# Holding back the loads of the spline weights and of the packed weights' rest

## The chip, the cores and the metric

The kernel runs on all 8 NeuronCores of one Trainium2 chip, one batch element per core; no core sends anything to another. The metric is the device time of the slowest core in microseconds, start to end. Lower is better.

## The reference

Each core has one batch element: `x` of 256 rows by 256, a context of 256 rows by 256, a mask. Everything is float32. Four blocks follow each other, each added to `x` with a gate `tanh(g)`:

```
x += tanh(g0) * attention(layernorm(x), ctx, mask)        # block A: one head
x += tanh(g0') * experts(layernorm(x))                    # block B: 4 experts, 256 -> 512 -> 256, gates by depth
x += tanh(g1) * kan(layernorm(q + attention(...)))        # block C: 8 heads, then a KAN layer:
                                                          #   silu(y) @ base.T + splines(y) @ (spline_w * scaler).T
x += tanh(g1') * (expert attention, then 16 experts)      # block D/F: top-2 of 8 heads, top-2 of 16 experts
```

In block C the spline weights (8 bases per input) are multiplied by a scaler before use, and the base weights are halved by the kernel, because it computes silu as half of (1 + tanh(y/2)) * y.

## The kernel before

The 256 rows of a core are two tiles of 128 rows (tile 0 and tile 1). Each engine has a list of steps written out by hand (`ORDER`), and carries them out strictly in that order; a step `up:3/1` is the step `up` with argument 3 for tile 1. Semaphores between the engines (`Signal`) say when a step's input is ready: `down_mm.at(t, k)` is raised by PE when the k-th `down` step of tile t is done, so `down_mm.at(0, 2)` stands for expert 1 of tile 0 and `down_mm.at(1, 1)` for expert 0 of tile 1.

All large weights are loaded by SyncE's (SP's) queue, in the order in which the code names them: the opening weights, small rows, parts of the packed weights, four units (one expert of block B each, `W1` and `W2`, 512 KB each), then `wq`, the scaler and the two halves of the spline weights (`scaler`, `SW`), two biases, the packed weights' rest (`load_packed("base", late_in)`), and units 4 to 7, which hold the 16 experts of block F. "The packed rest" is one transfer of 2711.5 KB: the base weights of the KAN layer and everything that blocks D and F keep in the packed tile. There are four unit slots, so `load_unit(4)` waits until expert 0 is done in both tiles, `load_unit(5)` until expert 1 is, and so on. An instruction that waits on SP holds back all that stands behind it on SP.

Around the change the orders are as follows (`...` leaves steps out).

```
PE   ... up:3/0 down:1/0 down:2/0 down:3/0 up:0/1 up:1/1 c_turn/0 down:0/1 c_query/0 b_columns/1 up:2/1
     c_scores:0/0 c_scores:1/0 up:3/1 b_bias/1 c_probs:0/0 c_scores:2/0 down:1/1 down:2/1 down:3/1 c_probs:1/0 ...
DVE  ... b_spread/1 spline_less:0 spline_upper:0 spline_less:1 spline_upper:1 c_scores:0/0 c_scores:1/0 ...
     c_scores:2/0 spline_less:2 spline_less:3 down:1/1 down:2/1 c_probs:0/0 down:3/1 c_stats/1 ...
ACT  ... up:2/1 c_scores:0/0 c_scores:1/0 halve_base c_scores:2/0 up:3/1 c_probs:1/0 c_scores:3/0 c_turn/1 ...
```

VectorE's `spline_less:0` (L1309) waits for the scaler and the first half of the spline weights, `spline_less:2` for the second half; `spline_upper` (L1314) and `spline_lower` (L1319) multiply by the scaler. ScalarE's `halve_base` (L997) waits for the packed rest (`late_in`). PE's `down(t, e)` waits for `hid_ready`, which ScalarE's `up(t, e)` (L956) raises, and for VectorE's earlier `down` (L1277). All of PE's matmuls of these steps go through one helper, L529.

Of the kernel before, what the change touches and what calls it, by code (L numbers as in the profile page):

```python
# [188 lines left out]
def build_program(nc, x_in, ctx_t, mask, opening, packed, rows, bias_q, bias_e, bias_o, bias_f, spline_w, spline_s,  # L189
                  units, out):  # L190
    with ExitStack() as ctx:
# [6 lines left out]
        def signal(name, engine, *raised_in):  # L198
            return Signal(sem(name), engine, raised_in)
# [170 lines left out]
        down_mm, down_added = signal("down_mm", "PE", "down"), signal("down_added", "DVE", "down")  # L370
# [37 lines left out]
        def window(g):  # L408

            return max(0, g * GROUP - MAXP), min(S, (g + 1) * GROUP + MAXP)  # L410

        def take_turns(engine, steps):
            for name, args, t in SCHEDULE[engine]:
                steps[name](*(args if t is None else (t, *args)))
# [3 lines left out]
        @block.sync  # L418
        def _(sp):
            def load_unit(u):  # L420
                if u >= SLOTS:
                    for t in range(T):
                        sp.wait_ge(*down_mm.at(t, u - SLOTS + 1))
                sp.dma_start(W1[u][:, :], units[u, :, 0:W1_COLS]).then_inc(w1_in[u], 16)
                sp.dma_start(W2[u][:, :], units[u, :, W1_COLS:W1_COLS + W2_COLS]).then_inc(w2_in[u], 16)

            def load_packed(name, arrived):
                lo, hi = CUTS[name]
                sp.dma_start(W[:, lo:hi], packed[:, lo:hi]).then_inc(arrived, 16)

            for k, arrived in enumerate((wk0_in, wq0_in)):
                for c in range(C):
                    sp.dma_start(FIRST[:, k, c, :], opening[k, c]).then_inc(arrived[c], 16)
            for c in range(C):
                sp.dma_start(FIRST[:, 2, c, :], opening[2, c]).then_inc(wv0_in, 16)
            sp.dma_start(ROW[:, :], rows.partition_broadcast(P)).then_inc(rows_in, 16)
            load_packed("wk", c_keys_in)
            load_packed("depth_gate", small_in)
            load_unit(0)
            sp.wait_ge(padding_zeroed, 1)  # L440
            sp.dma_start(BE[0:E0, :], bias_e).then_inc(expert_bias_in, 16)
            load_unit(1)
            load_unit(2)
            load_unit(3)
            load_packed("wq", wq_in)
            sp.dma_start(scaler[:, :, :], spline_s.rearrange("p (c o) -> p c o", c=C)).then_inc(spline_in[0], 16)
            for g in range(KGROUPS):
                sp.dma_start(SW[:, g * KGROUP:(g + 1) * KGROUP].rearrange("p k l c o -> p (k l c o)"), spline_w[g]
                             ).then_inc(spline_in[g], 16)
            sp.dma_start(BQ[0:EA, :], bias_q).then_inc(biases_in, 16)  # L450
            sp.dma_start(BO[0:EA, :], bias_o).then_inc(biases_in, 16)
            load_packed("base", late_in)
            for u in range(E0, UNITS):
                load_unit(u)

            def d_rel(t):
                sp.wait_ge(*rel_low.at(t, 1))
                sp.wait_ge(*rel_high.at(t, 1))
                sp.dma_start(rel_dram[t], RELR[t].rearrange("p r k -> p (r k)")).then_inc(rel_written[t], 16)

            def d_shear(t):
                sp.wait_ge(rel_written[t], 16)
                sp.wait_ge(*rel_filled.at(t, 1))
                for j in range(2):
                    g = 2 * t + j
                    lo, hi = window(g)
                    band = rel_dram[t]
                    first = band.offset + j * GROUP * RANKS * RP + lo - g * GROUP + RW // 2
                    shifted = bass.AP(band.tensor, first, [[RANKS * RP - 1, GROUP], [RP, RANKS], [1, hi - lo]])
                    sp.dma_start(BS[t][j * GROUP:(j + 1) * GROUP, :, lo:hi], shifted).then_inc(bias_in[t], 16)  # L470

            def finish(t):
                sp.wait_ge(*fd_added.at(t, len(DOWNS)))
                sp.dma_start(out[0, t * P:(t + 1) * P, :], OUT[:, t, :]).then_inc(stored, 16)

            take_turns("SP", {"d_rel": d_rel, "d_shear": d_shear, "finish": finish})
            sp.wait_ge(stored, 16 * T)
# [1087 lines left out]
```

## Time and profile before

| | before |
|---|---|
| median of 3 runs | 162.57 us (162.36 to 162.95) |
| the profiled execution | 162.11 us; span of its slowest core 160.4 us |
| spans of the 8 cores | 159.1 to 160.4 us |
| busy: PE / VectorE / ScalarE / GpSimd | 149.3 / 104.7 / 64.4 / 15.6 us |
| bytes moved by DMA | 18.19 MB, mean 113 GB/s |

The span runs from the first to the last instruction of a core; the run's own time has 1.7 us more around it. All times inside the span count from its start, on core 3, the slowest, where no other is named. PE is TensorE's matmuls, PEld its weight loads, DVE is VectorE, ACT ScalarE, POOL GpSimd, SPq the DMA instructions on SyncE's queue. A float32 matmul stands in the records as two.

### The profile page before, as it was taken

Reading aid. Unit: us, or ns where it says so; the run is one execution under the profiler, and the core shown is the slowest. Engines: PE = TensorE matmul, PEld = TensorE weight load, DVE = VectorE, ACT = ScalarE, POOL = GpSimd, SP = SyncE. Lnnn points to the kernel's source line nnn. Section 1 sums busy time; section 2 is a strip of 40 time slices with the busy share of each in tenths; the row PEclk is TensorE's granted clock in tenths of the full one; section 3 lists DMA queues with packets and bytes.
Section 4 is the critical chain, followed back from the end, with each engine's and each line's share of the span. In section 5 each row is a group of like instructions: output and inputs, shape, how many; then the busy total and the mean of one; then the engine's idle time right before and its main releaser. Section 6 shows DMA issues by size and latency. Waiting matters only on the chain.

```text
span 160.4 us, 2637 instructions; the slowest of 8 cores (159.1 to 160.4 us)
## 1 busy us (share of the span) xinstructions
PE 149.3 (93%) x884; PEld 122.6 (76%) x884; DVE 104.7 (65%) x326; ACT 64.4 (40%) x205; POOL 15.6 (10%) x28
## 2 busy tenths in 40 slices
PE   6989999999999988789999998999979999999991
PEld 6658899979978853457876786578858989998880
DVE  0073575126948596898779986778354585768994
ACT  3015133953555353895048003147136250482020
POOL 8120110001000010100110001000001051310000
PEclk9999999999999999999999999999999999999999
DMA  4999999999580599300000000111200011020001
GB/s 113 242 295 294 215 298 358 335 343 331 223 267 3 137 274 254 124 0 0 6 0 0 0 0 0 67 39 64 46 3 0 6 33 33 0 69 0 0 0 65
DMA packets 6436, 18.19 MB, mean 113 GB/s; under 512 B 772, under 2 KB 2968, under 8 KB 6040
## 3 DMA queue, kind: packets, MB, share of 16 engines
q1 hardware_dynamic: 5512, 16.73, 34.9%
q10 hardware_dynamic: 720, 0.79, 1.7%
q0 software_dynamic: 192, 0.52, 1.1%
q8 instruction: 7, 0.11, 0.3%
q14 instruction: 5, 0.04, 0.1%
HBM read 17.25 MB, written 0.79 MB: 112 GB/s over the span
## 4 chain that ended last, share of the span: by engine, by line
PE 77%; DMA 7%; ACT 6%; DVE 4%; issue 2%; ACTq 1%; DVEq 0%; SPq 0%; POOL 0%
PE psum L529 72%; DMA x_loaded<-in_x_in 4%; DMA room_late_tile<-rel_rows 2%; PE psum L554 2%; DMA rel_rows<-room_late_tile 2%; PE psum L689 1%; ACT room_late_tile L1048 1%; ACT room_probs_tile L978 1%; DVE probs_columns_tile L1293 1%; ACT room_late_tile L1011 1%; PE psum L788 1%; ACT probs_columns_tile L986 1%; ACT room_late_tile L1060 1%; PE psum L807 1%; ACTq L1074 1%
## 5 line engine op out<-in xcount | busy, mean ns | idle before, releaser
L529 PE MATMUL psum<-normed_columns_tile,w_slot 128*128 128x128 f32 x256 | 30.9, 276 | 0.0
L529 PEld LDWEIGHTS psum<-normed_columns_tile,w_slot 128*128 128x128 f32 x256 | 30.2, 192 | 0.8 <-issue 0.5
L529 PE MATMUL psum<-w_slot,hidden_columns_tile 128*128 128x256 f32 x128 | 29.7, 381 | 0.3 <-issue 0.2
L529 PEld LDWEIGHTS psum<-w_slot,hidden_columns_tile 128*128 128x128 f32 x128 | 23.4, 190 | 4.4 <-issue 1.7
L956 ACT ACTIVATE hidden_columns_tile<-psum,packed_weights 128x128 f32<-128x128 f32 x64 | 17.9, 378 | 12.7 <-PE psum L529 12.6
L500 POOL TENSOR_TENSOR rstd_tile<-rstd_tile,minus_half 128x1 f32<-128x1 f32 (+1 forms) x12 | 6.9, 577 | 98.5 <-DVE rstd_tile L1115 98.5
L1458 DVE SCALAR_TENSOR_TENSOR residual_rows_tile<-psum,gates_tile,residual_rows_tile 128x256 f32<-128x256 f32 x30 | 13.8, 481 | 2.5 <-PE psum L529 1.8
L529 PE MATMUL psum<-spline_weights,room_late_tile 128*128 128x256 f32 x64 | 14.4, 381 | 0.0
L529 PEld LDWEIGHTS psum<-spline_weights,room_late_tile 128*128 128x128 f32 x64 | 12.0, 190 | 2.2 <-issue 0.6
L529 PE MATMUL psum<-packed_weights,normed_columns_tile 128*128 128x512 f32 (+3 forms) x40 | 10.8, 398 | 0.1
L978 ACT ACTIVATE room_probs_tile<-psum,neg_max_tile 128x256 f32<-128x256 f32 x16 | 7.4, 470 | 5.8 <-DVE neg_max_tile L1286 5.8
L529 PE MATMUL psum<-packed_weights,room_late_tile 128*128 128x256 f32 (+1 forms) x40 | 9.3, 378 | 0.0
L1277 DVE SCALAR_TENSOR_TENSOR x_tile<-psum,gates_tile,x_tile 128x256 f32<-128x256 f32 x8 | 3.8, 478 | 7.6 <-PE psum L529 7.6
L529 PEld LDWEIGHTS psum<-packed_weights,normed_columns_tile 128*128 128x128 f32 x40 | 6.1, 190 | 3.0 <-issue 2.4
L529 PEld LDWEIGHTS psum<-packed_weights,room_late_tile 128*128 128x128 f32 x40 | 7.4, 190 | 1.0
L529 PE MATMUL psum<-ctx_columns,ident 128*128 128x256 f32 x32 | 8.0, 383 | 0.0
L529 PE MATMUL psum<-c_head_keys,query_columns_tile 128*128 128x512 f32 x16 | 7.9, 593 | 0.0
L1392 DVE COPY_PREDICATED room_late_tile<-one_hot_tile,psum 128x256 f32<-128x256 int32 x16 | 7.1, 443 | 0.9
L1286 DVE TENSOR_REDUCE neg_max_tile<-psum 128x2 f32<-128x512 f32 x8 | 5.5, 686 | 3.2 <-PE psum L529 3.2
L689 PEld LDWEIGHTS psum<-ident,room_probs_tile 128*128 128x128 f32 x32 | 3.6, 140 | 4.7 <-ACT room_probs_tile L978 4.2
L689 PE MATMUL psum<-ident,room_probs_tile 128*128 128x128 f32 x32 | 5.0, 279 | 2.2 <-ACT room_probs_tile L978 1.8
L529 PEld LDWEIGHTS psum<-ctx_columns,ident 128*128 128x128 f32 x32 | 5.8, 190 | 0.8 <-ACT probs_columns_tile L1053 0.2
(181 smaller groups left out, 224.2 us busy)
## 6 DMA issues: line engine op xcount, KB each, us to landing
w_slot<-in_units SPq DMA_DIRECT2D x16, 512.0 KB, 11.2
packed_weights<-in_packed SPq DMA_DIRECT2D x1, 2711.5 KB, 26.0
spline_weights<-in_spline_w SPq DMA_DIRECT2D x2, 1024.0 KB, 22.6
first_weights<-in_opening SPq DMA_DIRECT2D x6, 128.0 KB, 5.7
packed_weights<-in_packed SPq DMA_DIRECT2D x1, 512.0 KB, 8.7
rel_rows<-room_late_tile SPq DMA_DIRECT2D x2, 256.0 KB, 2.3
bias_rows<-in_rows SPq DMA_DIRECT2D x1, 328.5 KB, 8.2
ctx_columns<-in_ctx_t ACTq DMA_DIRECT2D x2, 128.0 KB, 3.7
```

The costliest lines, as they stand in the source:

```text
L500: nc.gpsimd.tensor_tensor(rstd[t][:, 0:n], rstd[t][:, 0:n], minus_half[:, 0:n], ALU.pow).then_inc(rstd_ready.sem, 1)
L529: return pe.matmul(o, a, b, start=start, stop=stop)
L554: last = pe.transpose(o, XN[t][:, c * P:(c + 1) * P], ident[:, :])
L689: last = pe.transpose(PS[t][:, 2, a:a + P], PC[t][j % 2][:, h, c * P:(c + 1) * P], ident[:, :])
L788: last = pe.transpose(PS[t][:, 1 + r, c * P:(c + 1) * P], BS[t][:, r, c * P:(c + 1) * P], ident[:, :])
L807: last = pe.transpose(PS[t][:, 1 + half, h * P:(h + 1) * P], EX[t][:, half * EH + h, :], ident[:, :])
L956: last = nc.scalar.activation(HID[t][n % 2][:, h, :], hidden(t, n)[:, h, :], ACT.Relu, bias=bias[:, h:h + 1])
L978: last = nc.scalar.activation(PC[t][j % 2][:, h, :], halves(t, j % 2)[:, h, :], ACT.Exp, bias=nmax[t][:, k:k + 1], accum_out=sums[t][:, k: ...
L1277: v.scalar_tensor_tensor(X[t][:, :], PS[t][:, 2 + e % 2, 0:256], gates[t][:, e:e + 1], X[t][:, :], ALU.mult, ALU.add).then_inc(down_added. ...
L1286: v.tensor_reduce(nmax[t][:, j * HEADS:(j + 1) * HEADS], halves(t, j % 2), AX_X, ALU.max, negate=True).then_inc(sc_max.sem, 1)
L1392: ins = v.copy_predicated(QS[t], OH[t][:, :, e:e + 1].bitcast(I32).broadcast_to((P, RANKS, HD)), PS[t][:, half, h * HD:(h + 1) * HD].rearr ...
L1458: ins = v.scalar_tensor_tensor(total, halves(t, 2 + n % 2)[:, h, :], gates[t][:, e:e + 1], QR[t][:, :], ALU.mult, ALU.add)
```

## The change

Two waits are put into SyncE's list. The first stands ahead of the scaler's load: SP waits until PE has done expert 1 of tile 0, and only then issues the scaler, the two halves of the spline weights and two small biases. The second stands ahead of the packed rest: SP waits until PE has done expert 0 of tile 1, then issues the packed rest and goes on to unit 4. The order of the loads and all computation stay as they are.

```diff
--- before.py
+++ after.py
@@ -443,12 +443,14 @@
             load_unit(2)
             load_unit(3)
             load_packed("wq", wq_in)
+            sp.wait_ge(*down_mm.at(0, 2))
             sp.dma_start(scaler[:, :, :], spline_s.rearrange("p (c o) -> p c o", c=C)).then_inc(spline_in[0], 16)
             for g in range(KGROUPS):
                 sp.dma_start(SW[:, g * KGROUP:(g + 1) * KGROUP].rearrange("p k l c o -> p (k l c o)"), spline_w[g]
                              ).then_inc(spline_in[g], 16)
             sp.dma_start(BQ[0:EA, :], bias_q).then_inc(biases_in, 16)
             sp.dma_start(BO[0:EA, :], bias_o).then_inc(biases_in, 16)
+            sp.wait_ge(*down_mm.at(1, 1))
             load_packed("base", late_in)
             for u in range(E0, UNITS):
                 load_unit(u)
```

## Rows read from the trace of the kernel before

**Rows 1.** The page: span, busy time by engine, chain that ended last by engine.
```profile
span 160.4 us, 2637 instructions; the slowest of 8 cores (159.1 to 160.4 us)
...
PE 149.3 (93%) x884; PEld 122.6 (76%) x884; DVE 104.7 (65%) x326; ACT 64.4 (40%) x205; POOL 15.6 (10%) x28
...
PE 77%; DMA 7%; ACT 6%; DVE 4%; issue 2%; ACTq 1%; DVEq 0%; SPq 0%; POOL 0%
```

**Rows 2.** The chain in order of time: start us, us, what.
```profile
33.06 0.20 issue
...
49.63 6.04 PE psum L529 x26
```

**Rows 3.** Timeline of SyncE's DMA queue: start us, us, engine, line, operation.
```profile
13.17 3.75 SPq L448 DMA_DIRECT2D spline_weights<-in_spline_w  x2
...
19.59 1.10 SPq L429 DMA_DIRECT2D packed_weights<-in_packed  x1
42.56 0.35 SPq L424 DMA_DIRECT2D w_slot<-in_units  x1
...
52.29 0.33 SPq L424 DMA_DIRECT2D w_slot<-in_units  x1
```

**Rows 4.** Issue to landing: both spline loads; packed rest; first half of unit 5.
```profile
DMA to landing us min/median/max: 21.9/22.6/23.2
...
DMA to landing us min/median/max: 26.0/26.0/26.0
...
DMA to landing us min/median/max: 5.1/5.1/5.1
```

**Rows 5.** Windows: us, busy us of each engine, PE clock, DMA share, GB/s.
```profile
30.00:34.00 4.00, 3.80 (x24) 3.20 (x24) 0.82 (x4) 3.93 (x14) 0.00 (x0) 1.00 1.07 361
...
36.00:40.00 4.00, 4.00 (x34) 3.90 (x33) 2.68 (x13) 1.14 (x5) 0.55 (x1) 1.00 1.03 339
...
60.00:64.00 4.00, 3.42 (x29) 1.73 (x27) 2.51 (x7) 1.53 (x5) 0.00 (x0) 1.00 0.94 248
```

**Rows 6.** Timeline of VectorE; in brackets the idle time before and its releaser.
```profile
41.34 0.68 DVE L1309 TENSOR_TENSOR spline_weights<-spline_weights 128x512 f32<-128x512 f32 x1
...
46.15 0.69 DVE L1286 TENSOR_REDUCE neg_max_tile<-psum 128x2 f32<-128x512 f32 x1 [1.94 <-PE psum L529]
...
51.13 1.28 DVE L1309 TENSOR_TENSOR spline_weights<-spline_weights 128x512 f32<-128x512 f32 x2
```

**Rows 7.** Timeline of ScalarE: halve_base, first of c_scores:2/0, up:3/1.
```profile
48.69 0.64 ACT L997 ACTIVATE packed_weights<-packed_weights 128x512 f32<-128x512 f32 x1
51.25 0.48 ACT L978 ACTIVATE room_probs_tile<-psum,neg_max_tile 128x256 f32<-128x256 f32 x1 [1.92 <-DVE neg_max_tile L1286]
...
52.25 1.14 ACT L956 ACTIVATE hidden_columns_tile<-psum,packed_weights 128x128 f32<-128x128 f32 x4
```

**Rows 8.** Timeline of PE: down:1/0; down:0/1; down:1/1 to 3/1; first of block F.
```profile
31.16 1.89 PE L529 MATMUL psum<-w_slot,hidden_columns_tile 128*128 128x256 f32 x8
...
40.57 1.89 PE L529 MATMUL psum<-w_slot,hidden_columns_tile 128*128 128x256 f32 x8
...
50.32 5.34 PE L529 MATMUL psum<-w_slot,hidden_columns_tile 128*128 128x256 f32 x24
...
122.99 2.03 PE L529 MATMUL psum<-normed_columns_tile,w_slot 128*128 128x128 f32 x16
```

**Rows 9.** Windows of half a microsecond, columns as in rows 5.
```profile
47.00:47.50 0.50, 0.50 (x7) 0.50 (x6) 0.49 (x1) 0.50 (x3) 0.00 (x0) 1.00 1.08 442
...
53.00:53.50 0.50, 0.50 (x4) 0.45 (x3) 0.00 (x0) 0.39 (x2) 0.00 (x0) 1.00 0.00 0
53.50:54.00 0.50, 0.50 (x5) 0.42 (x4) 0.00 (x0) 0.00 (x0) 0.00 (x0) 1.00 0.93 139
```

**Rows 10.** Core 6: PE's last matmuls, then windows after them, columns as before.
```profile
153.71 2.84 PE L529 MATMUL psum<-w_slot,hidden_columns_tile 128*128 128x256 f32 x11
...
158.00:159.00 1.00, 0.00 (x0) 0.00 (x0) 0.00 (x0) 0.00 (x0) 0.00 (x0) 0.85 0.79 262
159.00:160.00 1.00, 0.00 (x0) 0.00 (x0) 0.00 (x0) 0.00 (x0) 0.00 (x0) 0.50 0.00 0
```

## The prediction

> **What bounds the kernel now.** I read the page's busy line first: TensorE (PE) is busy in 93% of the span, the other engines in 65% or less [rows 1]. The page's chain of work that ended last gives PE 77% and all DMA 7%. So a load costs time only where an instruction on that chain waits for it. The chain of waits in order of time, from 40 to 59 us, shows that the stretch around the change is PE work almost without a break: nothing in it is a transfer [rows 2]. PE takes its steps in a fixed order, so in this stretch a delay of one PE step moves all that stands behind it.
>
> Next comes the DMA queue's own timeline (SP) [rows 3]. All the loads concerned are issued long before they are used: the two spline loads from 13.17 to 16.92 us, the scaler just ahead of them, the rest of the packed weights at 19.59. SP then waits until 42.56 for the two first experts, and issues unit 4. The times to landing [rows 4] say how deep the queue of transfers was: 21.9 us for the first half of the spline weights (landed at 35.1), 26.0 for the packed rest (landed at 45.6). The windows [rows 5] show the 16 DMA engines full in the stretches from 30 to 34 and 36 to 40 us, at 361 and 339 GB/s.
>
> Last, who needs what. VectorE first touches the spline weights at 41.34 (spline_less:0) and the second half at 51.13 [rows 6]. ScalarE scales the base weights (halve_base) at 48.69 [rows 7]. With the packed rest there at 45.6, that leaves 3.1 us to spare.
>
> **The change, part by part.** It adds two waits on SP; no transfer and no computation is added or removed.
>
> *First wait* (expert 1 of tile 0 done). That down step is the eight matmul records of 1.89 us from 31.16, so it ends at 33.05 [rows 8]. Behind the wait on SP stand the scaler, both spline loads and the two small biases. From the page's list of issues that is 256 + 1024 + 1024 + 12 KB = 2316 KB, or 2.37 MB. An idle queue starts to move bytes 1.2 us after an issue: unit 5 is issued at 52.29 and the windows show nothing until 53.5 [rows 3, 9]. At the 339 GB/s that the windows show for 36 to 40 us [rows 5], 2.37 MB take 7.0 us, so the engines are free again at 33.1 + 1.2 + 7.0 = 41.3 us. The scaler and the first half of the spline weights are 1280 KB = 1.31 MB, 3.9 us: landed at about 38.2, or 39.2 with 1 us for an uneven end (below). That is before the 41.34 at which VectorE asks. The bad end: at the 248 GB/s of 60 to 64 us [rows 5] and 1.8 us of overhead they land at 33.1 + 1.2 + 5.3 + 1.8 = 41.4. VectorE has a gap of 1.94 us ahead of its step at 46.15 [rows 6], so even that costs nothing. The second half has until 51.13, and the biases until the expert attention, which comes after the spline stage. First wait: 0 us.
>
> *Second wait* (expert 0 of tile 1 done). This signal is the one that unit 4 already waits for, so it comes at the same time: down ends at 40.57 + 1.89 = 42.46 and SP issues at 42.56 [rows 3, 8]. Now the packed rest goes out at 42.56 instead of 19.59, and unit 4 about 1 us later, behind it. The packed rest is 2711.5 KB = 2.78 MB. Its landing:
> issue 42.56, first bytes after 1.2 us, 2.78 MB at 339 GB/s = 8.2 us, and an overhead for the slow start and the uneven end of the 16 engines. For the overhead, the nearest row is unit 5's first half: 512 KB = 0.52 MB at the 248 GB/s of its stage is 2.1 us, with 1.2 us ahead 3.3 us, but it landed after 5.1 [rows 4], so 1.8 us more. Below, it may be nothing. A long stream hides part of it, so I take 1.0 us. Sum: 42.56 + 1.2 + 8.2 + 1.0 = 53.0 us, which is 4.3 us after ScalarE asked for it at 48.69.
>
> As a check on the rate: the Trainium skill ("DMA: Bandwidth & Descriptors", section Specifications) puts the HBM limit of one core at about 358 GB/s. With that figure the stream would take an estimated 7.8 us, and the stall below would be 1.6 us in place of 2.0. The trace agrees roughly: 339 GB/s over a 4 us window, though half a microsecond of it reached 442.
>
> *What the late landing stops.* halve_base stands in ScalarE's order ahead of c_scores:2/0 and up:3/1. In the trace halve_base takes 0.64 us (about 0.6 until the next may start), the exponentials of c_scores:2/0 run from 51.25 to 52.25 (1.0 us), and up:3/1 takes 1.14 us [rows 7]. With the landing at 53.0 they end at 53.0 + 0.6 + 1.0 + 1.14 = 55.7, and PE can begin down:3/1 at about 55.8 (0.1 for the two hand-overs). In PE's order, down:1/1, 2/1 and 3/1 are the 24 records from 50.32, 5.34 us in all; a record ends some 0.16 us after the next has begun, so each step takes 5.18 / 3 = 1.73 us, so down:3/1 began at 50.32 + 3.46 = 53.78 [rows 8]. ScalarE was done at 53.39: the slack is only 0.4 us. PE stands still for 55.8 − 53.8 = 2.0 us. Written generally, stall = landing − 51.0.
>
> *Is it given back?* Everything that PE does next is behind down:3/1 in its own order, and what VectorE and ScalarE do next waits for PE: VectorE's addition to x, from which tile 1's next norm follows, and ScalarE's copy of the transposed probabilities. No later step waits for an event fixed in time. Units 4 to 7 land some microseconds later: 4 x 1024 KB = 4.19 MB at 248 GB/s behind a landing at 55 are there by 72 us, and the first of them is read at 122.99 [rows 8]. So nothing is given back: +2.0 us.
>
> *Is anything won?* The queue is shorter from about 25 us on. But PE waits for no transfer from there to 50 us: its one gap is 0.20 us at 33.06 [rows 2]. The gain is between 0 and 0.2 us, and I take 0.
>
> **Sum.** The profiled execution took 162.11 us, with a span of 160.4: +2.0 gives 164.1. The median of the runs shown is 162.57, 0.46 above that execution, so against the median it is 164.6 us.
>
> Ends of the unknowns. Low: the stream runs at the 442 GB/s of the fastest half microsecond [rows 9] and there is no overhead: 42.56 + 1.2 + 6.3 = 50.1, before 51.0, stall 0. High: 248 GB/s and no overhead beyond: 11.2 us, landing at 55.0, stall 4.0.
>
> **Rivals.**
>
> *The packed rest comes in time (same).* It needs a landing before 51.8 (stall under 0.8 us). With 339 GB/s and no overhead it is at 52.0, so this case wants both an empty queue without any start-up loss and a rate above about 350. For it speaks that the windows reach 361 over 4 us [rows 5]; against it, that unit 5, which started on an idle queue, began slowly: 139 GB/s in its first half microsecond [rows 9]. Time: 162.6 to 163.3. This is the rival on the other side; it decides at a landing of 51.8.
>
> *Unit 4 shares the engines with the packed rest (slower still).* Unit 4 is issued 1 us behind it. If their packets mix, 3.83 MB must arrive: 11.3 us, landing at 55.1, stall 4.1, time 166.7. Before, the first half of the spline weights landed 3.4 us ahead of the second (13.2 + 21.9 = 35.1 against 15.3 + 23.2 = 38.5) [rows 4], in the order of issue, which speaks against it. By the Trainium skill ("DMA: Bandwidth & Descriptors", Queues, rings and completion order) each engine consumes one queue's descriptors in ring order, so by that rule unit 4 could not hold the packed rest back at all, and this rival's time would be the forecast's 164.6.
>
> *The stall lets PE's clock fall.* The granted clock is 1.00, the 2.4 GHz level, in the windows of this stretch [rows 5, 9]. After PE's last matmul on core 6, which ends at 156.55, the mean is 0.85 from 158 to 159 and then 0.50: full until about 158.7, then half, the 1.2 GHz level [rows 10]. So an idle time of 2.1 us ended at the low level. A stall of 2.0 us is near that. No row has matmuls at the low level; if PE worked for as long as 4 us at half speed, 2 us would be lost on top: 166.6. Against it: PE would be working on both sides of the stall, where on core 6 the engine was at its end.
>
> *The quieter queue helps (faster).* A gain of over 0.8 us would need four times the only gap that PE has there. I see no place for it.
>
> **Chances.** Late landing and a stall of 0.8 to 3.4 us: 0.70, time 163.4 to 166.0. In time: 0.14. Mixed with unit 4: 0.07. Clock falls: 0.05. Some gain over 0.8 us: 0.03; spline weights late after all: 0.01. A measurement of this kernel can tell about 0.5%, or 0.8 us, from no change. So faster 0.03, same 0.14, slower 0.83. Range: 163.0 (stall 0.4) to 166.6 (stall 4.0, the slow rate, and both slower rivals at its edge).
>
> **What the profile after would show.** SP's queue: scaler issued at about 33.1, packed rest at about 42.6, unit 4 right behind. Packed rest: about 10.4 us to landing. ScalarE: idle until about 53 ahead of L997, ended by the DMA of the packed weights. PE: a gap of about 2 us ahead of a matmul of w_slot and hidden_columns near 54 us, put down to ScalarE's L956, and the same distance kept from there to the end. VectorE's L1309 still at 41.3. The prediction is wrong if the packed rest lands before 51.8, if PE's gap is later made good, or if VectorE or the clock shows a loss that is not in the sum.

## The result: 3.7% slower

The changed kernel takes 167.77 us (median of 5 runs, 167.52 to 169.75) against 162.36 us of the kernel before beside it (161.83 to 162.95): a ratio of 1.037, 95% interval 1.032 to 1.042. The forecast was 164.6 us with a range up to 166.6. So the sign was right and the size was not: +5.4 us instead of +2.0. In some executions the chip is in a slower state, up to 187 us whatever the kernel; medians and ratios below leave those out.

Here is the page of the changed kernel: span, busy times, granted PE clock in 40 slices, and the chain that ended last. The lines that answer to them are in [rows 1].

```profile
span 166.0 us, 2637 instructions; the slowest of 8 cores (159.4 to 166.0 us)
...
PE 151.1 (91%) x884; PEld 123.8 (75%) x884; DVE 104.8 (63%) x326; ACT 64.2 (39%) x205; POOL 15.6 (9%) x28
...
PEclk9999999999999758999999999999999999999999
...
PE 79%; ACT 5%; DVE 4%; issue 4%; DMA 4%; ACTq 1%; DVEq 0%; POOL 0%
```

PE has the same 884 records, but is busy 1.8 us longer, and the clock line has a dent in slices 14 to 16. The chain has 4% of "issue", where there was 2%. The list of cores shows the second new thing: before, the cores lay between 159.1 and 160.4 us, and now they spread over 6.6 us.

```profile
core 0: 163.5 us, clock 1.000
core 1: 162.3 us, clock 0.996
core 2: 161.8 us, clock 0.996
core 3: 163.2 us, clock 0.990
core 4: 164.0 us, clock 0.987
core 5: 160.6 us, clock 1.000
core 6: 159.4 us, clock 0.998
core 7: 166.0 us, clock 0.978
```

Core 6 lost nothing, core 7 lost 5.7 us. The slowest core sets the time, so core 7 is the one to read. Its DMA queue (as [rows 3]), and the packed rest's issue with its time to landing (as [rows 4]):

```profile
33.37 0.33 SPq L447 DMA_DIRECT2D spline_scaler<-in_spline_s  x1
33.74 0.90 SPq L449 DMA_DIRECT2D spline_weights<-in_spline_w  x2
...
42.78 0.35 SPq L429 DMA_DIRECT2D packed_weights<-in_packed  x1
43.25 0.36 SPq L424 DMA_DIRECT2D w_slot<-in_units  x1
```
```profile
L429 SPq DMA_DIRECT2D packed_weights<-in_packed x1: 351/351/351, 42.8 to 42.8; - x1
...
DMA to landing us min/median/max: 12.5/12.5/12.5
```

The issues are where the forecast put them. The packed rest lands (its last bytes are in) at 42.8 + 12.5 = 55.3, not at 53.0. ScalarE's timeline (as [rows 7]) shows halve_base waiting for it, and behind it the exponentials and up:3/1:

```profile
55.31 0.63 ACT L999 ACTIVATE packed_weights<-packed_weights 128x512 f32<-128x512 f32 x1 [6.22 <-DMA packed_weights<-in_packed]
55.85 0.46 ACT L980 ACTIVATE room_probs_tile<-psum,neg_max_tile 128x256 f32<-128x256 f32 x1
...
56.74 1.14 ACT L958 ACTIVATE hidden_columns_tile<-psum,packed_weights 128x128 f32<-128x128 f32 x4
```

PE's timeline (as [rows 8]) shows the stall and what follows it. The 24 records of three down steps are now 16 and 8:

```profile
50.61 3.62 PE L531 MATMUL psum<-w_slot,hidden_columns_tile 128*128 128x256 f32 x16
57.98 3.75 PE L531 MATMUL psum<-w_slot,hidden_columns_tile 128*128 128x256 f32 x8 [3.76 <-issue]
61.53 1.06 PE L691 MATMUL psum<-ident,room_probs_tile 128*128 128x128 f32 x4
62.38 1.41 PE L531 MATMUL psum<-c_head_keys,query_columns_tile 128*128 128x512 f32 x2
63.63 0.38 PE L671 MATMUL psum<-ident,query_columns_tile 128*128 128x128 f32 x2
```

The stall is 3.76 us. Then the eight records of down:3/1 take 3.55 us from start to next start, where one such step took 1.73 before; the four transpositions 0.85 (0.43 before) and c_scores:3/0 1.25 (0.87). The windows say why (the third column from the right is the granted clock; DMA share and GB/s follow):

```profile
54.00:56.00 2.00, 0.22 (x2) 0.00 (x0) 1.08 (x2) 0.69 (x2) 0.00 (x0) 1.00 0.98 287
56.00:57.00 1.00, 0.00 (x0) 0.00 (x0) 0.00 (x0) 1.00 (x6) 0.00 (x0) 0.67 1.17 324
57.00:58.00 1.00, 0.02 (x1) 0.05 (x1) 0.00 (x0) 0.89 (x4) 0.00 (x0) 0.50 0.92 217
58.00:63.00 5.00, 5.00 (x13) 3.86 (x14) 1.09 (x3) 0.38 (x1) 0.00 (x0) 0.50 1.01 253
63.00:65.00 2.00, 2.00 (x25) 1.14 (x23) 1.17 (x4) 0.66 (x3) 0.55 (x1) 0.96 0.83 305
```

The clock fell to 0.50, the 1.2 GHz level, at about 56.3, some 2.1 us into the stall, and came back at about 63.2. From 57.98 on, 5.2 us of the low level held matmuls. They cost (3.55 − 1.73) + (0.85 − 0.43) + (1.25 − 0.87) = 2.6 us.

**The account of core 7**, from the starts of the same PE steps in both traces: 0.6 us later already before 50 us (the first loads came in later there), stall and its hand-overs 3.9, low clock 2.6; that is 7.1 us at 63.6. It keeps about this distance up to 118 us, where 1.0 us is given back, and ends 5.7 us behind, with another 0.4 us less in the last steps. The give-back of 1.0 us is in the expert attention: VectorE waits there for the band of relative scores that is read back from DRAM, 3.0 us on core 7 before, and 1.5 us now:

```profile
DVE room_late_tile L1408 <- DMA room_late_tile<-rel_rows: 3.0, 1, 3.0
...
DVE room_late_tile L1410 <- DMA room_late_tile<-rel_rows: 1.5, 1, 1.5
```

Before, all cores came to this read within a microsecond, each counted from its own start; now they come apart. That this is why it is shorter is likely but was not tried.

### The profile page after: what moved, and what is told of

It reads as the page before. It is cut to its first block, busy times and chain, and to the rows that moved or that the text cites. A ratio compares the mean times of both kernels' runs of the same rounds, so it can differ in the third digit from the quotient of the medians.

```text
span 166.0 us, 2637 instructions; the slowest of 8 cores (159.4 to 166.0 us)
## 1 busy us (share of the span) xinstructions
PE 151.1 (91%) x884; PEld 123.8 (75%) x884; DVE 104.8 (63%) x326; ACT 64.2 (39%) x205; POOL 15.6 (9%) x28
## 4 chain that ended last, share of the span: by engine, by line
PE 79%; ACT 5%; DVE 4%; issue 4%; DMA 4%; ACTq 1%; DVEq 0%; POOL 0%
PE psum L531 74%; DMA x_loaded<-in_x_in 4%; PE psum L556 2%; PE psum L691 1%; ACT room_late_tile L1062 1%; ACT room_probs_tile L980 1%; PE psum L809 1%; DVE probs_columns_tile L1295 1%; ACT room_late_tile L1013 1%; DVE room_late_tile L1429 1%; ACT probs_columns_tile L988 1%; ACTq L1076 1%; DVE bn_stats_tile L1110 0%; DVEq L191 0%; PE psum L708 0%
## 5 line engine op out<-in xcount | busy, mean ns | idle before, releaser
L531 PE MATMUL psum<-w_slot,hidden_columns_tile 128*128 128x256 f32 x128 | 31.7, 398 | 4.0 <-issue 4.0
L531 PEld LDWEIGHTS psum<-w_slot,hidden_columns_tile 128*128 128x128 f32 x128 | 24.4, 199 | 8.9 <-issue 5.8
L958 ACT ACTIVATE hidden_columns_tile<-psum,packed_weights 128x128 f32<-128x128 f32 x64 | 17.9, 378 | 12.7 <-PE psum L531 12.6
L691 PE MATMUL psum<-ident,room_probs_tile 128*128 128x128 f32 x32 | 5.5, 297 | 2.3 <-ACT room_probs_tile L980 1.8
## 6 DMA issues: line engine op xcount, KB each, us to landing
w_slot<-in_units SPq DMA_DIRECT2D x16, 512.0 KB, 12.6
packed_weights<-in_packed SPq DMA_DIRECT2D x1, 2711.5 KB, 12.5
```

The source lines that it names most:

```text
L531: return pe.matmul(o, a, b, start=start, stop=stop)
L691: last = pe.transpose(PS[t][:, 2, a:a + P], PC[t][j % 2][:, h, c * P:(c + 1) * P], ident[:, :])
L958: last = nc.scalar.activation(HID[t][n % 2][:, h, :], hidden(t, n)[:, h, :], ACT.Relu, bias=bias[:, h:h + 1])
```

## The experiments

All ten kernels were timed beside the kernel before: the changed kernel once more, only the second wait, halve_base later and PE kept at work on a chip where it took 163.2 us; the last two kernels on one where it took 163.2 us; the other four on one where it took 163.0 us. Ratios are against that kernel on the same chip. The edits are shown against the changed kernel, cut to what matters (`...` leaves lines out); only the last one is an edit of the kernel before. The tables over cores are from the profiled execution of each: landing in us after issue of the packed rest, PE's stall ahead of down:3/1, and how long the clock was at 0.50 between 50 and 66 us.

### The changed kernel once more

> The changed kernel once more beside the others, for comparison: 167 to 170 us, with another core as the slowest one, its packed rest landing 12 us or more after the issue and its clock at 0.5 behind the stall.

168.2 us, ratio 1.032 (1.027 to 1.036). The expectation held in the time, the late landing and the clock, but not in the core: core 7 is the slowest again, with core 4 only 0.1 us ahead of it. The pattern over the other cores has changed:

```
core                     0     1     2     3     4     5     6     7
first     landing     11.9  11.7  11.6  11.5  11.9  10.5   9.3  12.5
          stall       3.19  2.91  2.83  2.79  3.19  1.76  0.54  3.76
          low clock      0     0     0   3.4   3.4     0     0   6.8
          span       163.5 162.3 161.8 163.2 164.0 160.6 159.4 166.0
again     landing     10.3  12.9  12.7  11.6  12.9  11.3  10.4  12.3
          stall       1.56  4.14  3.92  2.85  4.14  2.55  1.60  3.55
          low clock      0   3.4   3.4     0   3.4   3.4     0   6.8
          span       160.5 165.1 164.7 161.9 165.9 163.6 160.6 166.0
```

The mean landing is 11.4 and 11.8 us after the issue, but at least one core in each has 12.5 or more, and the time is that of the slowest.

### Only the second wait

```diff
-            sp.wait_ge(*down_mm.at(0, 2))
```

> Only the second wait (packed rest and unit 4 held back), the spline loads as before. Theory 1, the late landing of the packed rest is the whole cause: the landing, PE's stall ahead of down:3/1 and the time stay as in the changed kernel, 167 to 169 us. Rival, the late spline loads share in it (the engines still busy with them, or VectorE late): 1 us or more is won, under 166.5 us, and the packed rest lands earlier than 11.6 us after its issue on most cores.

167.9 us, ratio 1.027 (1.020 to 1.034); landings 9.9 to 12.8 us after issue (mean 11.5), stalls up to 4.04. The second wait by itself gives the same picture as both.

### Only the first wait

```diff
-            sp.wait_ge(*down_mm.at(1, 1))
```

> Only the first wait; the packed rest goes out right behind the spline loads and the biases. Theory 1: 5.14 MB from about 34.5 us at 339 GB/s end near 49.7 us, so halve_base starts one or two us late, but the landing stays under the 51.0 us from which PE stalls: 0 to 0.5 us, within 0.5% of the kernel before (163.2 us on this chip in the runs shown). Rival, holding back the spline weights costs by itself: 164 us or more.

167.5 us, ratio 1.026 (1.023 to 1.029). The expectation was wrong, and this is the most useful of the runs. On core 1, the slowest, the packed rest is issued at 36.2, right behind the spline loads, and still lands at 55.1:

```profile
L429 SPq DMA_DIRECT2D packed_weights<-in_packed x1: 550/550/550, 36.2 to 36.2; - x1
...
DMA to landing us min/median/max: 18.9/18.9/18.9
```
```profile
30.00:34.00 4.00, 3.81 (x26) 3.29 (x25) 1.02 (x4) 3.91 (x13) 0.00 (x0) 1.00 0.01 5
34.00:36.00 2.00, 2.00 (x11) 1.74 (x11) 0.33 (x2) 0.77 (x3) 0.00 (x0) 1.00 0.34 59
36.00:40.00 4.00, 4.00 (x32) 3.85 (x31) 2.53 (x12) 0.64 (x4) 0.55 (x1) 1.00 0.99 239
40.00:44.00 4.00, 4.00 (x31) 3.77 (x30) 3.60 (x13) 2.12 (x9) 0.00 (x0) 1.00 1.03 323
44.00:48.00 4.00, 4.00 (x27) 3.04 (x26) 1.89 (x3) 2.29 (x9) 0.00 (x0) 1.00 0.99 316
48.00:52.00 4.00, 4.00 (x26) 3.29 (x25) 3.28 (x8) 1.30 (x6) 0.00 (x0) 1.00 0.98 304
```

From 30 to 36 us nearly nothing moves, and then 4 us at 239 GB/s (225 to 307 on the eight cores), where the kernel before had 361 and 339 [rows 5]. The wait let the DMA engines run dry, and they don't make up for it: the windows behind it have 304 to 323. All landings are between 51.8 and 55.1, the stalls between 0.96 and 3.37. The two waits are two ways to spend the same slack: in the kernel before the engines never stand still until the packed rest is in at 45.6, and PE stalls from a landing at 51.0 on, so there are some 5.4 us to lose, and each wait alone loses more.

### halve_base later in ScalarE's order

The order is broken here where the step leaves and where it comes in.

```diff
 c_query/0 up:2/1 c_scores:0/0 c_scores:1/0
-halve_base
 c_scores:2/0 up:3/1 c_probs:1/0 c_scores:3/0
 c_turn/1 c_probs:3/0 c_query/1 c_result/0
+halve_base
 c_scores:0/1 c_scores:1/1 kan_turn/0 kan_distance:0/0 kan_silu/0
```

> Both waits stay, only ScalarE's step halve_base moves from ahead of c_scores:2/0 to behind c_result/0 (about 61 us). Theory 1, the loss comes only from what stands behind halve_base on ScalarE: no stall, no fallen clock, 162.0 to 163.0 us. Rival, the late transfers disturb other steps too (contention, slower reads of SBUF): over 163.5 us.

163.4 us, ratio 1.000 (0.998 to 1.003), a little above the 163.0 expected at most because this chip's base is 163.2. Landings are as late as ever (10.3 to 12.6 us after issue), and nothing waits:

```profile
51.57 0.47 ACT L980 ACTIVATE room_probs_tile<-psum,neg_max_tile 128x256 f32<-128x256 f32 x1 [2.44 <-DVE neg_max_tile L1288]
...
61.99 0.62 ACT L999 ACTIVATE packed_weights<-packed_weights 128x512 f32<-128x512 f32 x1
```

So the whole loss runs through this one ScalarE step and what stands behind it. Late transfers as such cost nothing that this measurement shows.

### The base weights as a transfer of their own

```diff
-PARTS = ("depth_gate", "wk", "wq", "base")
+PARTS = ("depth_gate", "wk", "wq", "base", "q_w")
...
             load_packed("base", late_in)
+            load_packed("q_w", rest_in)
...
             def d_values_gate(t):
+                pe.wait_ge(rest_in, 16)
```

> Both waits, but the packed rest goes out as two transfers: the 256 KB of the base weights, for which halve_base waits, and then the other 2455 KB, for which PE waits before the expert attention. Theory 1: the base weights are there about 2 to 4 us after the issue, by 47 us, nothing waits, and the time is that of the kernel before, 162.5 to 164 us. Rival, any late traffic costs: over 164.5 us.

162.9 us, ratio 1.002 (0.998 to 1.005). The 256 KB land 2.8 to 4.2 us after their issue, and halve_base is back at its old place, without a wait:

```profile
49.05 0.64 ACT L1001 ACTIVATE packed_weights<-packed_weights 128x512 f32<-128x512 f32 x1
...
52.61 1.14 ACT L960 ACTIVATE hidden_columns_tile<-psum,packed_weights 128x128 f32<-128x128 f32 x4
```

### PE kept at work through the stall

Eight matmuls whose result nobody reads stand ahead of down:3/1.

```diff
+STALL_FILL = 8
...
-... c_scores:2/0 down:1/1 down:2/1 down:3/1
+... c_scores:2/0 down:1/1 down:2/1 stall_idle/0 down:3/1
...
+            def stall_idle(t):
+                pe.wait_ge(*sc_exp.at(t, 2))
+                for _ in range(STALL_FILL):
+                    mm(PS[t][:, 1, 0:256], ident[:, :], CT[:, 0, :])
```

> The changed kernel with 8 matmuls of 128x256 whose result nobody reads ahead of down:3/1, some 3.5 us of PE work in the place of the stall. Theory 2, the fallen clock adds to the stall on the slowest cores: the granted clock stays 1.0 in all windows to 70 us on every core, down:3/1 begins where the landing allows (up to 58 us), and the slowest core is 1.5 to 2.5 us faster than the changed kernel, 165 to 166.5 us. Rival, the stall alone is the loss: no gain, 167.5 to 169 us, or slower, as every core now pays at least 3.5 us.

166.4 us, ratio 1.020 (1.015 to 1.026), against 168.2 of the changed kernel on the same chip: 1.9 us faster by doing more work. Its slowest core, core 3, had a landing 12.6 us after the issue. PE's timeline and the windows there:

```profile
54.24 3.62 PE L532 MATMUL psum<-ctx_columns,ident 128*128 128x256 f32 x16
58.28 1.97 PE L532 MATMUL psum<-w_slot,hidden_columns_tile 128*128 128x256 f32 x8 [0.42 <-issue]
60.08 0.60 PE L692 MATMUL psum<-ident,room_probs_tile 128*128 128x128 f32 x4
```
```profile
54.00:57.00 3.00, 3.00 (x15) 2.64 (x15) 1.08 (x2) 1.39 (x5) 0.00 (x0) 1.00 0.99 294
...
58.00:63.00 5.00, 4.68 (x37) 3.49 (x38) 2.36 (x7) 1.44 (x5) 0.55 (x1) 1.00 0.96 256
```

down:3/1 takes 1.80 us from start to next start, the clock is 1.00, and all eight cores lie between 162.7 and 164.9 us. So the fallen clock is worth about 2 us of the change's 5, and the stall itself the rest.

The traces without the filling give the same price. In the two profiles of the changed kernel and the one with the second wait alone, the time from the start of down:3/1 to the end of the span is 105.5 to 106.1 us on the ten cores that kept the high level, 107.0 to 107.8 on the eleven that had the low one for 3.4 us, and 108.1 to 108.2 on the three that had it for 6.8 us.

### Nothing queued behind the packed rest

```diff
             load_packed("base", late_in)
+            sp.wait_ge(*down_mm.at(1, 4))
             for u in range(E0, UNITS):
```

> Both waits, and a third ahead of unit 4 (until the last expert of tile 1), so that nothing is queued behind the packed rest. Rival theory, unit 4 shares the engines with it: the landing comes earlier by 1 us or more on the mean of the cores (11.4 us after issue in the runs so far, 9.3 to 12.9), and the time falls to 166.5 us or less. If the spread comes from elsewhere: landings of 9.3 to 12.9 us as before and 167 to 169 us.

167.4 us, ratio 1.028 (1.025 to 1.032). Landings after issue are 11.2, 11.6, 10.2, 11.6, 11.2, 11.7, 11.0 and 10.1 us: mean 11.1 and worst 11.7, against 11.4 to 11.8 and 12.5 to 12.9 with unit 4 behind. Some 0.5 us of the mean and about 1 us of the worst may be unit 4's, less than the rival asked for; the time can't be told from the changed kernel's. The DMA packets agree: the packed rest is 128 packets of 21,692 bytes, and from the start of its last packet to the landing it is 1.1 to 1.2 us on all eight cores here, against 1.1 to 2.1 (mean 1.5) with unit 4 behind. Most of the lateness is there without it.

### The packed rest 1.9 us earlier

```diff
-            sp.wait_ge(*down_mm.at(1, 1))
+            sp.wait_ge(*xT_mm.at(0, COL_C))
```

> The second wait is for PE's transposition of tile 0 ahead of block C (about 40.6 us) in place of expert 0 of tile 1 (42.5 us). Theory 1 with stall = landing - 51.0: landings 9.5 to 13 us after the issue give stalls of 0 to 2.5 us, low clock on few cores or none, and 164.5 to 166 us. Rival, the engines are still busy with the spline loads and the landing does not move: 167 us or more.

167.2 us, ratio 1.024 (1.021 to 1.028). Neither expectation fits well. The issue moved from about 42.4 to 40.6 on most cores, but the landing grew to 12.1 to 13.9 us after it. On the mean of the cores the landing is at 53.8 us in the span, where the two profiles of the changed kernel have 53.5 and 54.2: nothing came of the earlier issue. The spline loads still hold the engines then; in the changed kernel their second half lands only between 42.5 and 46.2 us. The rival came nearer.

### Both waits, but never a dry queue

```diff
-            sp.wait_ge(*down_mm.at(0, 2))
+            sp.wait_ge(*down_mm.at(0, 1))
...
-            sp.wait_ge(*down_mm.at(1, 1))
+            sp.wait_ge(*down_mm.at(0, 2))
```

> Both waits stay, but for earlier signals: the spline loads wait for expert 0 of tile 0 (26.4 us, while earlier loads still keep the DMA engines busy), the packed rest for expert 1 of tile 0 (33.1 us, while the spline loads do). Theory 3, a wait costs only what it lets the engines run dry: no idle stretch of DMA between 2 and 43 us, the packed rest lands near 46 us, before the 48.7 us at which it is asked for, no stall, and the time is within 0.5% of the kernel before (163 us on this chip). Rival, issuing later costs even with full engines (rate or start of each transfer): landings after 49 us, stalls on some cores, over 164 us.

163.1 us, ratio 0.999 (0.997 to 1.001). The packed rest goes out at 33.4, later than before by 14 us, and lands between 45.9 and 48.6 on the eight cores; on core 6 at 47.5. Its landing, the windows and halve_base there:

```profile
DMA to landing us min/median/max: 14.1/14.1/14.1
```
```profile
32.00:34.00 2.00, 1.81 (x9) 1.31 (x8) 0.48 (x1) 1.98 (x9) 0.00 (x0) 1.00 0.94 270
...
40.00:42.00 2.00, 2.00 (x15) 1.87 (x15) 1.79 (x9) 1.33 (x6) 0.00 (x0) 1.00 1.04 334
```
```profile
48.95 0.64 ACT L999 ACTIVATE packed_weights<-packed_weights 128x512 f32<-128x512 f32 x1
```

The DMA share on this core is 0.86 or more in every 2 us window from 26 to 48. So issuing late costs no time as long as earlier transfers keep the engines busy and the slack is there; it gains nothing here either. But the expectation of a landing near 46 us was missed: the mean over the cores is 47.3, against 45.6 in the kernel before, so 1.7 us of the slack went all the same. From 30 to 34 us core 6 moved 280 GB/s here with its engines at 1.01, where the kernel before had 341 at 1.03 on the same core; over the eight cores it was 224 to 367 against 330 to 363. A slower stretch can thus come without a standstill; why is open.

### Holding back at the very start

```diff
                 sp.dma_start(FIRST[:, 2, c, :], opening[2, c]).then_inc(wv0_in, 16)
+            sp.wait_ge(ctx_loaded[1], 16)
             sp.dma_start(ROW[:, :], rows.partition_broadcast(P)).then_inc(rows_in, 16)
```

> The kernel before with one wait on SyncE's queue in another place: the small rows and all that is loaded behind them wait until the context is there (about 5 us), so that the opening weights and x have the DMA engines to themselves. The chain that ends last begins with 6 us of waiting for x. If x lands earlier by it: 0.3 to 1 us faster, 162.0 to 162.8 us. If the start is bound by latency, or units 1 to 3 come too late by the delay: the same or up to 1 us slower.

163.2 us, ratio 1.001 (0.998 to 1.003), on the kernel before. No gain: with less in the queue, the context, which now heads the chain on the slowest core, still took 4.8 us to land, and behind it in the chain now stands a unit's load with 12.9 us, which the kernel before does not have there. None of the ten beats the kernel before.

## Why the prediction was wrong, point by point

- *What bounds the kernel; who waits for whom.* Right. The new waits are at 33.4 and 42.8, halve_base is held by the packed rest, c_scores:2/0 and up:3/1 stand behind it, and PE stalls ahead of down:3/1 and nowhere else. The rule "stall = landing − 51.0" gives 4.0 to 4.3 us for core 7's landing at 55.3 and the trace has 3.76; halve_base moved later takes the whole loss away.
- *The landing.* This is the step that failed: "issue 42.56, first bytes after 1.2 us, 2.78 MB at 339 GB/s = 8.2 us, and an overhead ... I take 1.0 us", 10.4 us in all. It measured 9.3 to 12.5 us after the issue, mean 11.4. The sum was made for one core with a mean rate, while the slowest of eight decides. Before, with a deep queue, the landings of all cores lay within 25.4 to 26.5 us after the issue, and nothing in them told of a spread of 3 us. The packets of the packed rest show which terms were off: from the issue to its first packet 1.3 us on the mean of the cores, from there to its last packet 8.5, and from there to the landing 1.55; on core 7 these are 2.3, 8.4 and 1.8. So the stream was nearly right. The overhead was too small: its nearest row had said 1.8 us, no row spoke for taking 1.0, and core 7 took 1.8. And on core 7 the first bytes came 1.1 us later than forecast; its windows show next to no bytes up to 45.0, and 335 GB/s from there on:

```profile
43.50:45.00 1.50, 1.50 (x16) 1.50 (x14) 0.95 (x2) 0.63 (x2) 0.00 (x0) 1.00 0.04 16
45.00:52.00 7.00, 7.00 (x40) 5.30 (x40) 4.68 (x9) 3.08 (x12) 0.00 (x0) 1.00 1.06 335
```

  None of those 335 GB/s is unit 4's: its packets (4,096 bytes) start there at 53.27 us, as the last ones of the packed rest go out. The kernel before had a sign of a slow end too: on core 3 the DMA share was 0.55, with 221 GB/s, from 40 to 44 us, while the packed rest was still landing:

```profile
40.00:44.00 4.00, 4.00 (x31) 3.77 (x30) 3.58 (x12) 2.12 (x8) 0.00 (x0) 1.00 0.55 221
```

  The 442 GB/s of the prediction's check stand at 47 us and are no part of its window from 36 to 40 us.
- *The low clock.* This term was left out of the sum: it was a rival with a chance of 0.05, set apart from the late landing; in fact it comes with it. "A stall of 2.0 us is near that" was the right warning. Over the first profile, its repetition and the run with the second wait alone, 19 cores stalled for 2.08 us or more and the clock fell on 14 of them; it fell on none that stalled less. With eight cores, it fell on at least three in each of these executions. Price: 2.6 us in the account of core 7, about 2 us by the filled stall. The rival had 2 us, but by luck: it came from an assumed 4 us at half speed, and core 7 had 5.2 us of matmuls there. Core 7's 5.7 us are then the forecast's 2.0, 1.9 more of stall and hand-overs, 2.6 of low clock and 0.6 from its later start, less 1.4 given back.
- *The first wait: 0 us.* Right beside the second one, since VectorE waited for the spline weights only 0.4 and 0.7 us on two cores. But its working took 339 GB/s for the restart too. From 36 to 40 us the eight cores moved 244 to 337 GB/s, where the kernel before had 317 to 349. The first half landed at 37.5 to 41.9 us, on seven of the eight cores later than the forecast's 39.2 and near its bad end of 41.4, and the engines weren't free at 41.3, since the second half of the spline weights landed at 42.5 to 46.2. Alone, the first wait costs as much as both.
- *Given back: nothing.* Not quite: 1.4 us of 7.1 were, 1.0 of them at the read of the band from DRAM.
- *Unit 4 mixes in.* Its time of 166.7 was near the result for another reason; the run with unit 4 held back leaves it at most a small share, about 0.4 us at the end of the transfer.
- *No gain from a quieter queue.* Right in all runs.

## What to carry to other kernels

A wait ahead of a load is free only while earlier transfers keep the DMA engines full: count the slack of the last needed transfer (here 5.4 us), and subtract every microsecond in which the queue runs dry, plus a slow restart. When all cores restart their loads after a pause, take the landing of the slowest, not the mean. Ahead of a stall of 2 us or more, put a fallen clock into the sum, not among the rivals. And a step that needs only the first 256 KB of a 2.7 MB transfer should have them as a transfer of its own, or stand later in its engine's order.

## What the runs showed of the hardware

- A transfer of 2711.5 KB, issued on all eight cores at 41.6 to 42.8 us of their own spans, took 9.3 to 12.5 us to land; repeated, and with the second wait alone, up to 12.9. From core to core it differed by 3 us, and which core was last changed from run to run. What makes the spread stays open.
- After a pause of the DMA engines the stream can be slower for some microseconds: 225 to 307 GB/s over 36 to 40 us with the first wait alone, against 317 to 349 in the kernel before. But the second restart, of the packed rest, had 307 to 337 from 45 to 52 us, and a slow stretch also came without a standstill (280 GB/s over 30 to 34 us on core 6 with both waits moved earlier, its engines at 1.01). So the pause as the cause of the slow stretch is not shown, and why core 7 waited 2.3 us for its first bytes stays open.
- PE's clock falls in or just behind stalls of 2 to 4 us, but not with each: of two cores with a stall of 3.19 us in the same execution, core 4 had the low level and core 0 kept the high one. On core 4 the low level began at 57.4, 0.6 us after PE was back at work; over the three executions it began between 2.0 and 4.9 us after PE went idle. The low level lasted 3.4 us or 6.8 us. By the Trainium skill ("TensorE: Matmul & The Clock Gate", Part 1) the activity monitor's window runs freely and isn't tied to the kernel; the two cores with equal stalls agree with that.
- The rate of one core's stream stayed near the limit of about 358 GB/s that the Trainium skill ("DMA: Bandwidth & Descriptors", Specifications) gives for HBM: 335 GB/s from 45 to 52 us on core 7, 253 from 58 to 63. The kernel before has 361 over 4 us [rows 5], a little above it; there the measurement decides.
